# ScalarE's order of work in the FFN loop: four gelus, chunk, four gelus, chunk

## The edit

ScalarE's step begins with the wait for the output tiles of the step before (which the gelus overwrite the input of), does the first four gelus, then the even chunk, the other four gelus, and the odd chunk. The other engines' programs stay as they are.

```diff
                 def step(b, e, q):
-                    chunk(q * 2, q, 0)
+                    def activate(fs):
+                        for f in fs:
+                            for half in range(2):
+                                n = f * 2 + half
+                                act.wait_ge(hid_made, q * EH + (n + 1))
+                                act.activation(hid[:, f, half * HALF:(half + 1) * HALF], ph[:, n % 4, 0:HALF],
+                                               ACT.Gelu, bias=b1[:, e, f:f + 1]).then_inc(hid_ready, 1)
                     if not first_step(q, e):
                         act.wait_ge(out_made, q * B)
-                    for f in range(FT):
-                        for half in range(2):
-                            n = f * 2 + half
-                            act.wait_ge(hid_made, q * EH + (n + 1))
-                            act.activation(hid[:, f, half * HALF:(half + 1) * HALF], ph[:, n % 4, 0:HALF],
-                                           ACT.Gelu, bias=b1[:, e, f:f + 1]).then_inc(hid_ready, 1)
+                    activate(range(0, FT // 2))
+                    chunk(q * 2, q, 0)
+                    activate(range(FT // 2, FT))
                     chunk(q * 2 + 1, q, 1)
```

## What the kernel has to compute

```python
for ei in range(NUM_EXPERTS):                      # 4
    g = jnp.where(topk_i == ei, w, 0.0).sum(-1)
    hh = jax.nn.gelu(x @ W1[ei] + b1[ei], approximate=False)   # 256 -> 512
    out = out + g[..., None] * (hh @ W2[ei] + b2[ei])          # 512 -> 256
# and, for the gates, over edges and loops:
e = leaky_relu(a_src[src] + a_dst[dst], 0.2)
ee = jnp.exp(e - e_max[dst])
alpha = ee / (segment_sum(ee, dst) + 1e-16)
agg = segment_sum(h[src] * alpha[:, :, None], dst)
```

## Where the time went without the edit

| what | value |
|---|---|
| median time | 3807.73 us |
| the profiled execution: time, span | 3808.26 us, 3806.6 us |
| PE busy | 1408.5 us (37%) |
| DVE busy | 1840.2 us (48%) |
| ACT busy | 1331.5 us (35%) |
| POOL busy | 2280.1 us (60%) |
| L1082, POOL gathers from ffn_rows, x1024 | 1038.3 us, 1014 ns each; idle before 534.6 us |
| L1888, ACT gelus, x224 | 133.1 us, 634 ns each; idle before 155.5 us |

### One profiled run, no edit

One profiled execution on the slowest core, in us unless ns is written; L12 is line 12 of the kernel. 1 busy time (PEld: TensorE's weight loads), 2 busy tenths in 40 slices (PEclk: granted clock), 3 DMA queues, 4 the chain that ended last, 5 costly groups with the idle time before them and its releaser, 6 DMA issues. The chain is left out here.

```text
span 3806.6 us, 23862 instructions
## 1 busy us (share of the span) xinstructions
PE 1408.5 (37%) x4222; PEld 882.4 (23%) x4222; DVE 1840.2 (48%) x3791; ACT 1331.5 (35%) x3328; POOL 2280.1 (60%) x2236
## 2 busy tenths in 40 slices
PE   2455511212222122121043756566656557562000
PEld 1242211111111111110032434333433234341000
DVE  6666843878888788885724112111211111121148
ACT  1232123666666666673211313222222223131100
POOL 3714476666666666642857666666666666666750
PEclk8578755555555555555555878777877678786555
DMA  5221264755566566545323112111111111121165
GB/s 164 66 79 32 64 191 149 252 187 195 186 195 204 177 202 199 189 169 181 98 77 86 35 23 45 32 22 34 36 32 34 34 32 37 23 45 25 16 225 190
DMA packets 243019, 405.77 MB, mean 107 GB/s; under 512 B 54595, under 2 KB 199474, under 8 KB 235536
## 3 DMA queue, kind: packets, MB, share of 16 engines
q1 hardware_dynamic: 152516, 272.95, 20.6%
q0 software_dynamic: 84080, 125.81, 15.2%
q10 hardware_dynamic: 6364, 6.40, 0.5%
HBM read 209.05 MB, written 195.97 MB: 106 GB/s over the span
## 5 line engine op out<-in xcount | busy, mean ns | idle before, releaser
L1082 POOL DMA_INDIRECT stage_got<-ffn_rows,stage_idx x1024 | 1038.3, 1014 | 534.6 <-issue 335.4
L1082 POOL DMA_INDIRECT stage_got<-gnn_rows,stage_idx x784 | 785.0, 1001 | 391.9 <-issue 279.6
L1911 DVE TENSOR_TENSOR stage_yrow<-stage_po,stage_b 128x256 f32<-128x256 f32 x196 | 76.6, 420 | 1066.3 <-PE stage_po L1865 458.6
L1853 PE MATMUL stage_ph<-ffn_xt_all,stage_w 128*128 (+1 forms) x896 | 458.1, 656 | 348.0 <-ACT stage_hid L1888 178.9
L1160 DVE TENSOR_TENSOR_SCAN stage_y<-stage_decays,stage_y 128x960 f32<-128x960 f32 (+2 forms) x288 | 526.6, 1876 | 14.2 <-ACT stage_decays L1127 10.7
L1865 PE MATMUL stage_po<-stage_w,stage_hid 128*128 128x256 f32 x1568 | 401.5, 417 | 230.7 <-issue 141.8
L1865 PEld LDWEIGHTS stage_po<-stage_w,stage_hid 128*128 128x128 f32 x1568 | 319.9, 208 | 317.0 <-issue 184.6
L1121 ACT ACTIVATE stage_weights<-stage_chunk_parts 128x64 f32<-128x64 f32 (+1 forms) x120 | 28.8, 240 | 1018.4 <-DVE stage_chunk_parts L1115 790.4
L1182 ACT ACTIVATE stage_rows<-stage_y 128x896 f32<-128x896 f32 x224 | 372.6, 1817 | 4.1 <-issue 4.0
L1853 PEld LDWEIGHTS stage_ph<-ffn_xt_all,stage_w 128*128 128x128 f32 x896 | 203.0, 231 | 593.8 <-issue 373.0
L1137 DVE TENSOR_TENSOR stage_y<-stage_got,stage_weights 128x64 f32<-128x64 f32 (+1 forms) x424 | 307.1, 820 | 32.2 <-issue 18.2
(11 more groups left out here) (440 smaller groups left out, 2557.4 us busy)
## 6 DMA issues: line engine op xcount, KB each, us to landing
state_gnn<-stage_rows SPq DMA_DIRECT2D x56, 1848.0 KB
y<-stage_yrow SPq DMA_DIRECT2D x28, 896.0 KB
tail_fin_y<-y SPq DMA_DIRECT2D x7, 3584.0 KB
stage_got<-ffn_rows,stage_idx POOLq DMA_INDIRECT x1024
stage_got<-gnn_rows,stage_idx POOLq DMA_INDIRECT x784
state_ffn<-stage_rows SPq DMA_DIRECT2D x64, 192.0 KB
mix_rows<-stage_mix_parts SPq DMA_DIRECT2D x49, 131.0 KB
x_again_mix<-mix_rows SPq DMA_DIRECT2D x7, 917.0 KB
```

Source lines behind the costliest of these rows:

```text
L1082: pool.indirect_dma_start(out=got[:, u, t, :], out_offset=None, in_=self.row_dram[g.name][:, :], in_offset=bass.IndirectOffsetOnAxis(ap=id ...
L1853: mm = pe.matmul(ph[:, n % 4, 0:HALF], w1[:, e, k, f * P:(f + 1) * P], xt_all[:, k, bass.ds(b * (B * P) + half * HALF, HALF)], start=(k == ...
```

## A guess before measuring

The prediction took a ring through several engines, not one busy engine, to bound the loop. Eighth gelus 5.3 us earlier over 28 steps made 148 us; counting a quarter, 37 us, it forecast 3771 us, range 3690 to 3825.

## Measured

Run time went up by 1.8%.

The changed kernel takes 3874.58 us (median of 8 runs) against 3807.87 us before: a ratio of 1.0177, 95% interval 1.0158 to 1.0196, so it is slower by 66.7 us: under 2%, but clear of the noise. The forecast was 3771 us, faster, with a range that ends at 3825.

What follows compares the result with a forecast made beforehand.

Steps and rivals of the forecast that it cites:

- GpSimd's wait for an index copy: GpSimd between gather chunks: 180.3 us over 24 waits for the odd chunk's copy, the most the change can win by itself.
- the last gelu ends earlier: ScalarE's eighth gelu in a step: near 2833.4 in place of 2838.7, 5.3 us earlier, with two more table loads paid.
- 37 us: Gain counted from the earlier eighth gelu over 28 steps: a quarter of the 148 us possible if all reached the odd chunk.
- the even chunk's exponentials come about 2.0 us later: ScalarE, behind the fourth gelu and a 1.28 us table load: exponentials at 2825.9 in place of 2823.86.
- The doubt about the stall: VectorE's third take, 23 us after the last gelu: if its stall ends with the gathers, an earlier first take waits longer.
- a quarter of 148 us: Share counted as gain, 37 us; 148 us is 28 steps' saving if all of it reached the odd chunk.
- The way named for a slower end: Even chunk behind late TensorE products holds back its index copy and VectorE: 92 us over 28 steps, 3900 us; slower 0.19.

## Afterwards

### Why the prediction was wrong

The main cause of the 66.7 us: in the new order two table loads and four gelus stand on ScalarE between the moment when the last output tiles are signalled and the even chunk's exponentials, and it is that chunk's index copy that GpSimd now waits for. In one step of the kernel after, ScalarE needs 4.9 us there (from 2866.12 to 2871.06) and VectorE has the logits ready after 2.8 us (at 2868.95). So the exponentials, the index copy behind them and the gathers come some 2.1 us later than the logits allow; over 28 steps that is an estimate of 59 us. With the gelus computed as exponentials, so that no table is loaded, the new order takes 0.9987 of the time before (0.9961 to 1.0012) in place of 1.0177. Its step falls from 52.5 to 50.2 us and GpSimd's waits for index copies from 254.8 to 183.3 us; they were 180.3 before. The same edit to the old order gives 0.9991, and the wait for the output tiles moved ahead of the even chunk with no gelus behind it 1.0011: neither the loads in their old place nor the wait costs time that can be told from noise.

Point by point:

- That GpSimd's wait for an index copy is what the change can win or lose was right. Its idle time ahead of the gathers rose by 67.6 us, and the span by 66.4. Whose copy it waits for was read wrongly. The prediction took the 180.3 us of such waits in the kernel before as waits for the odd chunk's copy, 7.5 us a step. In the trace 15 of the 24 waits (104.2 us) end with the odd chunk's copy, eight (75.8 us) with the even chunk's, and one of 0.3 us lies in the rounds of edges alone; 7.5 us is the mean of a wait, not of a step, and the window of the 24 waits begins at 2250 us, behind the first steps (the first gelu is at 2090.7). One of the eight, in the kernel before: the copy is the even chunk's, as the load for the gelus follows it, and it releases the gathers.

```profile
2791.67 0.20 ACT L1128 ACTIVATE stage_idx<-setup_src_ffn 128x16 int32 x1
...
2793.94 1.28 ACT L1888 ACT_TABLE_LOAD   x1
```

```profile
2792.74 0.99 POOL L1082 DMA_INDIRECT stage_got<-ffn_rows,stage_idx  x1 [9.06 <-ACT stage_idx L1128]
```

- That the last gelu ends earlier was right. It was to end 7.5 us after the even chunk's exponentials began (the prediction's own terms add up to 2833.0 and not 2833.4, which makes it 7.1); it ended 6.8 us after (2818.55 to 2825.39), where it had been 14.9 us. The second four gelus ran back to back, so their products were made under the chunk, as said. What it was to bring, 37 us, did not come: with no table loads in either, the new order took 3774.45 us and the old one 3781.47, which is within the noise.
- That the even chunk's exponentials come about 2.0 us later came out near the measured 2.1 us, but by luck: the prediction had the fourth gelu wait for its products and counted one load behind it, while in that step of the kernel after the four gelus ran back to back, and two loads and four gelus, less the time for the logits, make up the delay. Here lies the step that failed: the sum counted the earlier gelus as a gain for the odd chunk and put nothing against it for the even chunk. It took for granted that GpSimd waits for the odd chunk alone. In the kernel after, all 25 waits from 2250 to 3700 us end with the even chunk's copy. In that step the odd chunk's copy is made at 2836.46, while the gathers wait until 2873.18 for the even chunk's copy of 2872.12.
- The doubt about the stall was right and did not go far enough. The prediction said that if the stall ends when the gathers end, an earlier first take only waits longer, and still counted a quarter of 148 us. The stall did not stay with the third take; it moved to the fourth to seventh, ahead of the even chunk, and in 19 of the 25 steps with a wait its last takes began 3.4 to 4.1 us after the last gather (in the step of the kernel before that starts its exponentials at 2823.86, 3.8 us). So in these steps the way to the restart of the gathers begins at the same event as in that one, and the work between it and the index copy decides. With GpSimd made to pause between its two gather chunks until the output tiles are signalled, the same new order took 0.9749 of the time before (0.9706 to 0.9792), with a step of 46.3 us in place of 52.5. The pause was not tried in the old order.
- The way named for a slower end, the even chunk held back, is what happened, but not for the reason named, products that TensorE issues late. It was priced at 92 us, with 3.28 us a step; some 2.1 us were real in the 19 steps, since 2.8 us of ScalarE's work is hidden under VectorE's takes and logits. In five steps the gelus did wait for late products, and VectorE stood 8.1 to 16.7 us for the weights. But there the output tiles had come early, and GpSimd stood only 6.6 to 9.2 us in place of the 10.6 to 11.4 us of the 19.

The Trainium skill, "ScalarE: Activation LUTs", section "What ACT_TABLE_LOAD costs", gives about 1283 ns for a load and some 1380 ns more for a drain. The trace agrees on the load (1.28 us, mean 1283 ns); the first gelu follows the load within 0.01 us (2866.12 + 1.28 to 2867.41), so no drain shows after it here. Two loads, four gelus and a short copy kept ScalarE for 4.94 us, and the same work without the loads for 2.33 us where the gelus were exponentials (2859.94 to 2862.27): that is 1.3 us for a load, with no drain beside it, and for this kernel the measurement decides.

### What to carry to other kernels

When two pieces of work change places on an in-order engine, ask not only which consumer gets its input earlier but which one the slowest engine will then be waiting for, and follow the chain from the last late event to that one. A change of activation table is free where the engine waits anyway (the old order took 0.9991 of its time without any) and cost the 1.8% where it stood between a late signal and the copy that restarts the gathers. If a stall ends at the same event whatever the order of work, it belongs to that event: change the event, as the pause did, before reordering what waits behind it.

### What the runs showed of the hardware

TensorE's signals come late while GpSimd streams gathers. In the step of the kernel after that starts its gathers at 2820.67, all 56 output matmuls were issued by 2839.4 and the profile ends them at 2839.55, but VectorE took the fourth of the seven tiles at 2850.45 and the last three between 2865.18 and 2866.7, and ScalarE, which waited for the same tiles, went on at 2866.12. In the same stretch TensorE itself slowed: the next step's 16 product matmuls, 6.18 us in the kernel before, came nearly all one at a time with up to 2.3 us between them. The clock did not begin this: it was granted in full (1.00, the 2.4 GHz level) from 2836 to 2845 us, in which the first gaps of 0.66 and 2.26 us lie, and was at 0.50 (1.2 GHz) only later, from 2850 to 2862 us. The last takes began about 4 us after the last gather, and with GpSimd made to wait for the tiles between its two gather chunks, a pause of 4.28 us let four tiles through. A shorter break in the kernel after did the same without an edit: GpSimd stood 1.97 us ahead of the gather at 2582.85, and four tiles were taken from 2582.91 to 2587.41, 1.5 us apart.

The stall does not begin with the gathers: after the restart at 2820.67 three tiles were still taken, at 2829.23, 2830.96 and 2832.80. What it is in the chip that holds the signals back was not tried and stays open, and so does whether the matmuls themselves or only their signals come late; the runs show only that the stall comes under a long stream of gathers and that a break in the stream lifts it.

The Trainium skill, "Perfetto Trace Analysis", section "Summary: the profiler window per engine type", says that TensorE's reported end is an estimate and that the propagation of its semaphore is not in the window. The trace fits this: between the end that the rows give for the output matmuls (2839.55) and the last takes lie some 26 us of which their row shows nothing.
